# FFN weights turned by DMA transposes in place of TensorE matmuls, in an attention + gated FP4 FFN block on eight cores

## Chip, cores, metric

One Trainium2 chip, all eight NeuronCores, one launch. Each core takes half of the query tokens of one of four sequences (four 128-token tiles of its eight, 512 queries) and the keys and values of all 1024 tokens; nothing passes between cores. The metric is the device time of the slowest core, in microseconds; 2% is about what counts as a difference.

## The reference

```
xn  = layernorm(x)                                      # x: 4 x 1024 x 512
q, k, v = split(xn @ Wqkv + bqkv)                       # 16 heads of 32
a   = softmax(q k^T / sqrt(32) + alibi_causal) @ v
s   = a @ Wo + bo
# FP4 weights: 8 codes in an int32, one f16 scale for 128 inputs and one output
w_gu, w_down = table[codes] * scales                    # 2816 x 512, 512 x 1408
h   = silu(xn @ w_gate^T) * (xn @ w_up^T)
y   = h @ w_down^T;  y = y / rms(y)
out = x + s * silu(y)
```

All is f32 in the reference. The kernel carries each operand of a product as two f16 halves (high, and low = value - high) and adds three products (high*high, high*low, low*high).

## The kernel before

**Layout.** The FFN weights come as codes with the output on the partitions, and a product needs them with the input on the partitions, so each 128x128 block must be turned. The work on weights is cut into 35 turns, called dec d: each has one group of 128 inputs of up to four tiles of 128 outputs. They belong to nine batches, six of gate and up (four turns each; those of the last have two blocks, the others four) and three of down (4, 4 and 3 turns of four blocks). Turns 0 to 3 are made in the prologue, turns 4 to 34 in the loop, one a step, at the steps 2 to 5, 8 to 15, 22 to 25, 29 to 32, 34 to 37, 39 to 42 and 44 to 46 (`dec_at`). The first product that reads batch 0 is gate 0 at step 0; batch 1 is first read at step 11, batch 2 at 22, batch 3 at 33, batch 4 at 39, batch 5 at 45, the down batches from step 48 on.

**How a turn is made before.** VectorE unpacks the codes of a batch to fp8 bits (`decode`, two halves of three instructions each). GpSimd lays the scales on diagonals: identity times scales (`lay_scales`, four for each batch). TensorE multiplies codes by diagonals, which turns and scales a block at once, into one of two PSUM banks pt (`turn_weights`, line 677). Those banks are a ring of units in a fixed order (`unit`), shared with the transposes of x, of the probabilities and of the output; a unit waits for the readers of the unit two before it. Of 35 turns, 16 are read from PSUM by ScalarE (high half, line 848) and by VectorE (low half, line 1021). The other 19 are "staged": ScalarE copies PSUM to f32 in SBUF (line 885) and takes the high half from there (888), and GpSimd subtracts (533).

**Order of work.** There is no scheduler at run time: each engine has one instruction stream written out by hand, and they meet at semaphores. The prologue follows the list `PROLOGUE`: layernorm and transposes of x (x 0 to 7), v products (v 0 to 7), the first q/k projections (qk 0, 1, 2) and dec 0 to 3. Then come scores 0 and 1 and a loop of 66 steps (s = 0 to 65). A step has the scores of step s + 2 (heads x four query tiles = 64 of them), the transposes of the probabilities of s - 1, the products with values of s - 2, and one to three pieces of the projections and the FFN from `PLAN`, a list that spreads them evenly. Gate 0 starts in step 0. After the loop comes the output projection (line 775).

**SP's queue** issues all DMAs, in order. After the loads of inputs it copies, for each head, q (four DMAs) and k (four) from the projection's layout to the one that the scores need. Head 0's q loads wait for the low halves of qk 0 and 1 (GpSimd, line 525), its k loads for qk 2. From head 2 on the loads wait for all scores of the head two before.

## Time and profile before

| | |
|---|---|
| median of 3 runs | 279.7 us (261.86 to 298.67) |
| the profiled execution | 261.16 us |
| its span on the slowest core (core 6) | 259.4 us (other cores 256.9 to 259.3) |
| busy: TensorE / its weight loads | 245.8 us / 146.3 us |
| busy: VectorE, ScalarE, GpSimd | 196.7, 175.3, 123.8 us |

The span goes from the first to the last instruction of a core; the profiled execution's own time includes what lies around it. PE is TensorE's products, PEld its weight loads, DVE VectorE, ACT ScalarE, POOL GpSimd, SPq the time for which SP's queue is held by an issue. L677 is line 677.

### The profile page before, as it was taken

The page shows a single profiled execution, that of the slowest core. Times are in us where ns is not written, and L with a number is a line of the kernel's source. Part 1 is how long each engine was busy: PE and PEld are TensorE (multiplying, and loading weights), DVE is VectorE, ACT ScalarE, POOL GpSimd, SP SyncE. Part 2 cuts the span into 40 slices and gives each one's busy share as a digit, 9 for nine tenths or more (in the row PEclk, how much of TensorE's full clock was granted, in tenths as well). Part 3 has the DMA queues.
Part 4 walks back from the last instruction along what each step waited for, and adds up shares of the span by engine and source line. Part 5 has one row for each costly group of instructions (what it writes and reads, how often), then busy time and mean ns, then how long its engine had stood idle before and what let it go on. Part 6 is the DMA issues. An engine that isn't in the chain of part 4 may idle for free.

```text
span 259.4 us, 5488 instructions; the slowest of 8 cores (256.9 to 259.4 us)
## 1 busy us (share of the span) xinstructions
PE 245.8 (95%) x1945; PEld 146.3 (56%) x1945; DVE 196.7 (76%) x432; ACT 175.3 (68%) x314; POOL 123.8 (48%) x143
## 2 busy tenths in 40 slices
PE   7889999699897999999999999999999999999993
PEld 2445544266564666656666666666666656666541
DVE  4688895467799998777878879897879668777344
ACT  3434458358978798866887887968686668678220
POOL 2024888706758266733144864656141140305783
PEclk9999999889999999999999999999999999999998
DMA  6899102220202020232011020202042110500004
GB/s 181 228 307 292 53 0 61 61 53 11 63 0 65 0 54 12 67 101 53 18 48 45 16 54 10 55 14 58 6 128 111 44 50 14 162 3 1 4 0 162
DMA packets 14795, 17.28 MB, mean 67 GB/s; under 512 B 3120, under 2 KB 9392, under 8 KB 14640
## 3 DMA queue, kind: packets, MB, share of 16 engines
q1 hardware_dynamic: 14768, 16.93, 23.4%
q8 instruction: 16, 0.26, 0.4%
q14 instruction: 11, 0.09, 0.1%
HBM read 9.58 MB, written 1.05 MB: 41 GB/s over the span
## 4 chain that ended last, share of the span: by engine, by line
PE 82%; ACT 5%; issue 3%; DVE 3%; DMA 3%; POOL 2%; SPq 1%; POOLq 0%; ACTq 0%; DVEq 0%
PE work L656 47%; PE pt L648 14%; PE ops L761 7%; PE longs L741 4%; DMA h_region<-in_wqkv 3%; PE pt L677 3%; PE longs L775 2%; PE shorts L741 2%; POOL wgu_sb L533 1%; ACT wqkv_sb L841 1%; ACT pt_sb L848 1%; PE work L775 1%; PE shorts L775 1%; ACT tf L860 1%; PE work L694 1%
## 5 line engine op out<-in xcount | busy, mean ns | idle before, releaser
L1021 DVE SCALAR_TENSOR_TENSOR pt_sb<-pt,pt_sb 128x512 f16<-128x512 f32 (+1 forms) x96 | 54.8, 597 | 27.8 <-ACT pt_sb L848 27.5
L656 PE MATMUL work<-xT,wgu_sb 128*128 128x512 f16 x264 | 65.4, 383 | 2.2 <-POOL wgu_sb L533 2.2
L848 ACT ACTIVATE pt_sb<-pt 128x512 f16<-128x512 f32 (+1 forms) x96 | 46.5, 518 | 17.1 <-PE pt L648 17.0
L872 ACT ACTIVATE scores_sb<-scores_sb,mn 128x256 f32<-128x256 f32 (+1 forms) x64 | 52.8, 825 | 2.5 <-DVE mn L1075 2.4
L648 PE MATMUL pt<-ident,scores_sb 128*128 128x128 f32 x320 | 46.4, 275 | 0.7 <-ACT x_region L885 0.4
L552 POOL TENSOR_TENSOR x_region<-ident,scales_in 128x512 f16<-128x512 f16 (+2 forms) x36 | 34.5, 968 | 22.5 <-DVE code_bits L1052 15.7
L648 PEld LDWEIGHTS pt<-ident,scores_sb 128*128 128x128 f32 x320 | 37.5, 142 | 12.7 <-issue 3.6
L656 PEld LDWEIGHTS work<-xT,wgu_sb 128*128 128x128 f16 x264 | 23.9, 99 | 24.0 <-issue 3.4
L656 PE MATMUL work<-xT,wqkv_sb 128*128 128x512 f16 x144 | 35.1, 379 | 0.0
L1075 DVE CUSTOM_DVE_ANT_0 scores_sb<-longs,dist 128x1024 f32<-128x1024 f32 (+1 forms) x32 | 34.6, 1081 | 0.0
L656 PE MATMUL work<-wqkv_sb,h_region 128*128 128x512 f16 x132 | 31.4, 379 | 0.0
L761 PEld LDWEIGHTS ops<-vals,pt_sb 128*128 128x128 f16 x640 | 28.0, 97 | 4.5
L761 PE MATMUL ops<-vals,pt_sb 128*128 128x66 f16 x640 | 29.8, 193 | 0.0
L575 POOL TENSOR_TENSOR h_region<-th,h_region 128x512 f16<-128x512 f32 x11 | 12.7, 1158 | 34.5 <-ACT h_region L920 34.5
L656 PE MATMUL work<-wqkv_sb,xT 128*128 128x512 f16 x84 | 19.1, 379 | 1.1 <-DVE xT L1019 1.1
L656 PEld LDWEIGHTS work<-xT,wqkv_sb 128*128 128x128 f16 x144 | 13.1, 97 | 12.1
L525 POOL TENSOR_TENSOR qk_nat<-tf,qk_nat 128x512 f16<-128x512 f32 x12 | 14.8, 1232 | 10.5 <-ACT qk_nat L867 10.4
L1075 DVE CUSTOM_DVE_ANT_0 scores_sb<-shorts,dist 128x256 f32<-128x256 f32 (+1 forms) x32 | 17.5, 547 | 3.0 <-PE shorts L741 3.0
L656 PEld LDWEIGHTS work<-wqkv_sb,h_region 128*128 128x128 f16 x132 | 12.0, 98 | 11.6
L741 PE MATMUL longs<-k,q 128*128 128x512 f16 x64 | 17.7, 359 | 0.0
L533 POOL TENSOR_TENSOR wgu_sb<-x_region,wgu_sb 128x512 f16<-128x512 f32 (+1 forms) x14 | 15.7, 1123 | 2.7 <-ACT wgu_sb L888 2.7
L563 POOL TENSOR_TENSOR xo<-ored,rsum 128x128 f32<-128x128 f32 x16 | 6.7, 421 | 20.0 <-DVE ored L1084 19.9
(88 smaller groups left out, 338.1 us busy)
## 6 DMA issues: line engine op xcount, KB each, us to landing
k<-qk_nat SPq DMA_DIRECT2D x64, 64.0 KB, 2.0
h_region<-in_wqkv SPq DMA_DIRECT2D x12, 256.0 KB, 7.5
q<-qk_nat SPq DMA_DIRECT2D x64, 32.0 KB, 1.8
x_region<-in_x SPq DMA_DIRECT2D x6, 256.0 KB, 8.1
x_region<-in_wo SPq DMA_DIRECT2D x1, 1024.0 KB, 4.9
x_region<-in_x SPq DMA_DIRECT2D x1, 1024.0 KB, 5.1
out<-x_region SPq DMA_DIRECT2D x4, 256.0 KB, 2.1
code_region<-in_gu_packed SPq DMA_DIRECT2D x1, 704.0 KB, 9.1
```

The source lines that it names most:

```text
L525: nc.gpsimd.tensor_tensor(qk_nat[:, buf, 1, cols], tf[:, i % 2, :], qk_nat[:, buf, 0, cols], ALU.subtract).then_inc(qk_lo, 1)
L533: nc.gpsimd.tensor_tensor(lo, staged[:, n % 2, 0:dec_width(d)], hi, ALU.subtract).then_inc(dec_lo, 1)
L552: nc.gpsimd.tensor_tensor(diag[k % 2][:, q * n * P:(q + 1) * n * P].rearrange("p (b e) -> p b e", b=n), ident16[:, :].unsqueeze(1).broadca ...
L575: nc.gpsimd.tensor_tensor(hT[i][:, 1, :], th[:, i % 2, :], hT[i][:, 0, :], ALU.subtract).then_inc(h_lo, 1)
L648: mm = nc.tensor.transpose(pt[u % 2][:, i * P:(i + 1) * P], source(i), ident[:, :])
L656: mm = nc.tensor.matmul(dst, *terms[i], start=(i == 0), stop=(i == n - 1))
L741: mm = nc.tensor.matmul(slots[s % 2][:, c:e], q4[:, h % 2, i * P:(i + 1) * P], k4[:, h % 2, c:e], start=True, stop=True)
L761: mm = nc.tensor.matmul(dst, pt_sb[:, place, c, b * P:(b + 1) * P], vals[:, t, h, :], start=(t == 0 and c == 0), stop=(t == 2 * i + 1 and ...
L848: nc.scalar.activation(dst, src, ACT.Copy, scale=scale).then_inc(unit_hi, 1)
L872: nc.scalar.activation(scores_of[n], scores_of[n], ACT.Exp, bias=mn[:, s % 4:s % 4 + 1], scale=-1.0).then_inc(exp_done, 1)
L1021: nc.vector.scalar_tensor_tensor(out=dst, in0=src, scalar=scale, in1=hi, op0=ALU.mult, op1=ALU.subtract).then_inc(unit_lo, 1)
L1075: nc.vector.tensor_tensor_reduce(scores_of[n], slots[s % 2][:, 0:WIDTH[n]], dist[:, S - WIDTH[n]:S], -SLOPES[s // QT] / QK_SCALE ** 2, 3e3 ...
```

## The change

TensorE no longer turns weights. GpSimd multiplies codes (fp8, every second byte) by scales (now f32, converted once) into a staged f32 row block in SBUF (`dec_scaled`). ScalarE copies the high half to a row buffer, and VectorE (turns 0 to 3 and the even ones) or GpSimd (the odd ones) subtracts for the low half (`dec_to_lo`). SP then issues one DMA transpose of the whole row buffer, 128 x 1024 f16 = 256 KB, to the weights' place (`turn_weights`; two smaller ones for each turn of batch 5), one step after the high half. There are four row buffers; ScalarE waits for the transpose four turns back. The diagonals, the f16 identity and the turns' units in the PSUM ring are gone.

In the prologue, decode(0, 1) goes ahead of the readings of v 4, x 6 and x 7 on VectorE, dec 0 to 3 move up, decode(1, 0) and (1, 1) come behind them, and v 7 on TensorE moves behind scores 0 and 1. GpSimd converts the scales and makes the products of dec 0 to 3 among the low halves of qk 0 and 1, with the bias after all of these. SP's order is turn 0, turn 1, q of head 0, turn 2, turn 3, k of head 0, q and k of head 1. In the loop, SP's loads for head s // 4 + 2 come at the steps s = 1, 5, 9, ..., ahead of the turn of that step. ScalarE takes h's high half one step later (`halve_h`).

```diff
-STAGED = 1
+ROWS = 4
...
-                ("qk", 0), ("v", 4), ("x", 6), ("x", 7), ("v", 5), ("qk", 1), ("dec", 0), ("qk", 2), ("dec", 1),
-                ("dec", 2), ("v", 6), ("dec", 3), ("v", 7)]
+                ("qk", 0), ("v", 4), ("x", 6), ("x", 7), ("dec", 0), ("v", 5), ("dec", 1), ("qk", 1), ("dec", 2),
+                ("dec", 3), ("qk", 2), ("v", 6), ("v", 7)]
...
+    LO_BY_DVE = [d<4 or d%2==0 for d in range(DECS)]
...
+        dec_rows = [x_region[:, n * 512:(n + 1) * 512].bitcast(F16).rearrange("p (c n) -> p c n", c=2) for n in range(ROWS)]
...
+            def turn_weights(d):
+                k = batch_of[d]
+                kind, first, no, _ = batches[k]
+                g = d - first_dec[k]
+                if d == first_dec[k] and RING <= k < GU_BATCHES:
+                    sp.wait_ge(work_full, number["up", 2 * (k - RING) + 1] + 1)
+                if d == first_dec[GU_BATCHES]:
+                    sp.wait_ge(work_full, number["qk", 3 * GROUPS - 1] + 1)
+                sp.wait_ge(*lo_made(d))
+                if kind == "gu" and no < 4:
+                    for c in range(2):
+                        sp.dma_start_transpose(wgu_sb[:, k % RING, g, c, 0:no * P].rearrange("p (t f) -> p t f", f=P),
+                                               dec_rows_of(d, c)).then_inc(dec_turned[d % ROWS], 16)
+                    return
+                turned = wgu_sb[:, k % RING, g, :, :] if kind == "gu" else wdn_sb[:, first + g, :, :]
+                sp.dma_start_transpose(turned.rearrange("p c (t f) -> p (c t) f", f=P),
+                                       dec_rows[d % ROWS].rearrange("p c n -> p (c n)")
+                                       ).then_inc(dec_turned[d % ROWS], 16)
+
+            turn_weights(0)
+            turn_weights(1)
+            load_queries(0)
+            turn_weights(2)
+            turn_weights(3)
+            load_keys(0)
+            load_queries(1)
+            load_keys(1)
+            for s in range(STEPS):
+                if s % QT == 1 and s // QT + 2 < HEADS:
...
+                    load_queries(h)
+                    load_keys(h)
+                if s - 1 in dec_at:
+                    turn_weights(dec_at[s - 1])
...
+            def dec_scaled(d):
+
+                pool.wait_ge(codes, batch_of[d] + 1)
+                if d == 0:
+                    pool.wait_ge(scales_done, 1)
+                    pool.wait_ge(unit_full, unit["x", 5] + 1)
+                if d >= 2:
+                    pool.wait_ge(*lo_made(d - 2))
+                made, scales = dec_blocks(d)
+                nc.gpsimd.tensor_tensor(staged[:, d % 2, 0:dec_width(d)].rearrange("p (t n) -> p t n", n=P), made,
+                                        scales, ALU.mult).then_inc(dec_made, 1)
...
-                    diag[k % 2][:, q * n * P:(q + 1) * n * P].rearrange("p (b e) -> p b e", b=n),
-                    ident16[:, :].unsqueeze(1).broadcast_to([P, n, P]),
-                    scales_in[:, scale_at[k] + q * n:scale_at[k] + (q + 1) * n].unsqueeze(2).broadcast_to([P, n, P]),
-                    ALU.mult).then_inc(diag_done, 1)
+                pool.wait_ge(dec_hi, d + 1)
+                nc.gpsimd.tensor_tensor(dec_rows_of(d, 1), staged[:, d % 2, 0:dec_width(d)], dec_rows_of(d, 0),
+                                        ALU.subtract).then_inc(dec_lo[0], 1)
             def head_out(h):
@@ -597,28 +634,24 @@
                 token_scales(j)
                 if j >= 5:
                     normalise(tiles[-1])
+            pool.wait_ge(scales_loaded, 32)
+            nc.gpsimd.tensor_scalar(scales_f32[:, :], scales_in[:, :], DEC_SCALE, None, ALU.mult).then_inc(scales_done, 1)
+            dec_scaled(0)
+            dec_scaled(1)
+            dec_scaled(2)
+            qk_to_lo(0)
+            dec_scaled(3)
+            qk_to_lo(1)
+            qk_to_lo(2)
             pool.wait_ge(bias_in, 16)
             nc.gpsimd.tensor_scalar(bv_sb[:, :], bv_sb[:, :], V_SCALE, None, ALU.mult).then_inc(bias_done, 1)
-            for q in range(4):
-                lay_scales(0, q)
-            qk_to_lo(0)
-            qk_to_lo(1)
-            dec_to_lo(0)
-            qk_to_lo(2)
-            dec_to_lo(1)
-            lay_scales(1, 0)
-            dec_to_lo(2)
-            lay_scales(1, 1)
-            dec_to_lo(3)
-            lay_scales(1, 2)
-            lay_scales(1, 3)
             for s in range(LAST + 1):
+                if s - 1 in dec_at and not LO_BY_DVE[dec_at[s - 1]]:
+                    dec_to_lo(dec_at[s - 1])
+                if s + 1 in dec_at:
+                    dec_scaled(dec_at[s + 1])
...
-                if s in diag_at:
-                    lay_scales(*diag_at[s])
-                if s in dec_at:
-                    dec_to_lo(dec_at[s])
...
-            def turn_weights(d):
-
-                k, u = batch_of[d], unit["dec", d]
-                g = d - first_dec[k]
-                _, _, no, ng = batches[k]
-                pe.wait_ge(codes, k + 1)
-                pe.wait_ge(diag_done, 4 * (k + 1))
-                unit_free(u)
-                for b in range(no):
-                    block = b * ng + g
-                    codes_of = code_bits[:, k % 2, block, :, :].bitcast(F8).rearrange("p q b -> p (q b)")[:, 0:256:2]
-                    mm = nc.tensor.matmul(pt[u % 2][:, b * P:(b + 1) * P], codes_of,
-                                          diag[k % 2][:, block * P:(block + 1) * P], start=True, stop=True)
-                mm.then_inc(unit_full, 1)
...
-            for kind, i in PROLOGUE:
+            for kind, i in PROLOGUE[:-1]:
...
             scores(1)
+            piece(*PROLOGUE[-1])
...
+                act.wait_ge(dec_made, d + 1)
+                if d >= ROWS:
+                    act.wait_ge(dec_turned[d % ROWS], turned_count(d - ROWS))
+                else:
+                    act.wait_ge(unit_full, unit["x", 3] + 1)
+                nc.scalar.copy(dec_rows_of(d, 0), staged[:, d % 2, 0:dec_width(d)]).then_inc(dec_hi, 1)
...
+                for kind, i in ENDED[s - 1] if s else []:
+                    halve_h(kind, i)
...
-            nc.vector.tensor_copy(ident16[:, :], ident[:, :]).then_inc(ident16_done, 1)
             decode(0, 0)
+            decode(0, 1)
             prologue_lo("v", 4)
             prologue_lo("x", 6)
             prologue_lo("x", 7)
-            decode(0, 1)
+            dec_to_lo(0)
             prologue_lo("v", 5)
+            dec_to_lo(1)
+            w_to_lo(1, 0)
+            dec_to_lo(2)
+            dec_to_lo(3)
             decode(1, 0)
             decode(1, 1)
-            w_to_lo(1, 0)
             prologue_lo("v", 6)
             w_to_lo(1, 1)
-            prologue_lo("v", 7)
...
+                if s in dec_at and LO_BY_DVE[dec_at[s]]:
                     dec_to_lo(dec_at[s])
```

## Rows read from the trace of the kernel before

**Rows 1.** The page: span, and busy time of each engine with its share.
```profile
span 259.4 us, 5488 instructions; the slowest of 8 cores (256.9 to 259.4 us)
...
PE 245.8 (95%) x1945; PEld 146.3 (56%) x1945; DVE 196.7 (76%) x432; ACT 175.3 (68%) x314; POOL 123.8 (48%) x143
```

**Rows 2.** The page: the chain that ended last, its share by engine and line.
```profile
PE work L656 47%; PE pt L648 14%; PE ops L761 7%; PE longs L741 4%; DMA h_region<-in_wqkv 3%; PE pt L677 3%; PE longs L775 2%; PE shorts L741 2%; POOL wgu_sb L533 1%; ACT wqkv_sb L841 1%; ACT pt_sb L848 1%; PE work L775 1%; PE shorts L775 1%; ACT tf L860 1%; PE work L694 1%
```

**Rows 3.** Stretches: length; busy PE, PEld, DVE, ACT, POOL (count); granted clock; DMA share, GB/s.
```profile
36.00:48.50 12.50, 9.89 (x57) 4.58 (x56) 8.92 (x13) 9.45 (x17) 11.37 (x11) 1.00 0.19 47
...
48.50:66.00 17.50, 17.44 (x127) 10.00 (x127) 10.44 (x24) 10.85 (x19) 6.79 (x7) 0.90 0.15 37
...
66.00:82.00 16.00, 13.65 (x118) 8.65 (x119) 14.23 (x33) 13.54 (x25) 11.41 (x13) 1.00 0.17 42
...
100.00:125.00 25.00, 25.00 (x224) 15.92 (x222) 19.36 (x46) 19.65 (x36) 11.99 (x16) 1.00 0.22 58
```

**Rows 4.** Timeline of PE, 36 to 82 us: start, us, instruction, [idle before it].
```profile
36.68 0.38 PE L677 MATMUL pt<-x_region,code_bits 128*128 128x128 f16 x4 [0.33 <-issue]
...
36.90 2.75 PE L656 MATMUL work<-xT,wqkv_sb 128*128 128x512 f16 x12
...
42.75 2.75 PE L656 MATMUL work<-wqkv_sb,xT 128*128 128x512 f16 x12
...
45.60 0.28 PE L741 MATMUL shorts<-k,q 128*128 128x256 f16 x1
...
48.52 2.39 PE L656 MATMUL work<-xT,wgu_sb 128*128 128x512 f16 x8 [2.20 <-POOL wgu_sb L533]
```

**Rows 5.** The chain in order of time: start, us, what.
```profile
55.55 1.73 PE work L656 x8
...
244.58 1.94 PE shorts L775 x9
```

**Rows 6.** Timeline of all engines, 30 to 54 us: POOL's low halves of qk 0 and 1.
```profile
36.54 2.51 POOL L525 TENSOR_TENSOR qk_nat<-tf,qk_nat 128x512 f16<-128x512 f32 x2
```

**Rows 7.** Who waited for whom: us in total, times, longest.
```profile
PE pt L677 <- DVE wgu_sb L1021: 2.1, 2, 1.6
...
SPq L488 <- POOL qk_nat L525: 14.4, 1, 14.4
```

**Rows 8.** Groups by line and form, whole span: shapes, count | busy, mean ns | idle.
```profile
L677 PE MATMUL pt<-x_region,code_bits 128*128 128x128 f16 x132 | 12.9, 218 | 2.8 <-DVE wgu_sb L1021 2.1 <-issue 0.3
...
L552 POOL TENSOR_TENSOR x_region<-ident,scales_in 128x512 f16<-128x512 f16 x28 | 28.8, 1040 | 20.8 <-DVE code_bits L1052 14.0 <-DVE code_bits L1057 5.8 <-PE pt L648 0.9
...
L885 ACT ACTIVATE x_region<-pt 128x512 f32<-128x512 f32 x17 | 10.1, 596 | 3.3 <-PE pt L677 3.1
...
L533 POOL TENSOR_TENSOR wgu_sb<-x_region,wgu_sb 128x512 f16<-128x512 f32 x12 | 14.4, 1198 | 2.7 <-ACT wgu_sb L888 2.7
...
L1010 DVE SCALAR_TENSOR_TENSOR wqkv_sb<-h_region,wqkv_sb 128x512 f16<-128x512 f32 x12 | 8.2, 704 | 1.7 <-ACT wqkv_sb L841 1.7
...
L593 POOL TENSOR_TENSOR x_region<-x_region,tf 128x512 f32<-128x512 f32 x4 | 5.1, 1272 | 0.3
```

**Rows 9.** Timeline of SP's queue, 0 to 100 us: time the queue is held by issues.
```profile
1.63 0.43 SPq L454 DMA_DIRECT2D ident<-in_const_ident  x1
...
4.00 3.62 SPq L442 DMA_DIRECT2D x_region<-in_x  x4
...
7.65 2.05 SPq L450 DMA_DIRECT2D h_region<-in_wqkv  x2
...
15.97 8.71 SPq L450 DMA_DIRECT2D h_region<-in_wqkv  x6
...
41.69 2.49 SPq L497 DMA_DIRECT2D k<-qk_nat  x4
```

**Rows 10.** DMA issues: KB each, median us from issue to landing.
```profile
k<-qk_nat SPq DMA_DIRECT2D x64, 64.0 KB, 2.0
...
out<-x_region SPq DMA_DIRECT2D x4, 256.0 KB, 2.1
```

More of the change, by code:

```diff
@@ L196, in gated_attention_ffn @@
     bits_at = {bits_from[k] + 2 * h: (k, h) for k in range(2, len(batches)) for h in range(2)}
-    diag_at = {bits_from[k] + q: (k, q) for k in range(2, len(batches)) for q in range(4)}
     dec_at = {dec_from[k] + g: first_dec[k] + g for k in range(1, len(batches)) for g in range(batches[k][3])}
-    assert len(dec_at) == DECS - first_dec[1] and len(diag_at) == 4 * (len(batches) - 2)
+    assert len(dec_at) == DECS - first_dec[1]
     unit = {}
     for item in PROLOGUE:
-        if item[0] in ("x", "dec"):
+        if item[0] == "x":
             unit[item] = len(unit)
@@ L314, in gated_attention_ffn @@
         ident_in = sem("ident_in")
-        ident16_done = sem("ident16_done")
         small_in = sem("small_in")
@@ L426, in dec_width, with dec_rows_of, lo_made, turned_count @@
             return batches[batch_of[d]][2] * P
-        def dec_dst(d):
+        def dec_rows_of(d, c):
+            return dec_rows[d % ROWS][:, c, 0:dec_width(d)]
+        def lo_made(d):
+            return dec_lo[LO_BY_DVE[d]], sum(LO_BY_DVE[e] == LO_BY_DVE[d] for e in range(d + 1))
+        def turned_count(d):
+            return 16 * sum(1 + (dec_width(e) < 4 * P) for e in range(d % ROWS, d + 1, ROWS))
+        def dec_blocks(d):
             k = batch_of[d]
-            kind, first, _, _ = batches[k]
             g = d - first_dec[k]
-            return [wgu_sb[:, k % RING, c, g, 0:dec_width(d)] if kind == "gu" else wdn_sb[:, c, first + g, :]
-                    for c in range(2)]
+            _, _, no, ng = batches[k]
+            made = code_bits[:, k % 2, 0:no * ng, :, :].bitcast(F8).rearrange("p (t g) q b -> p g t (q b)", g=ng)[:, g, :, 0:256:2]
+            at = scale_at[k]
+            scales = scales_f32[:, at:at + no * ng].rearrange("p (t g) -> p g t", g=ng)[:, g, :]
+            return made, scales.unsqueeze(2).broadcast_to([P, no, P])
         block = ctx.enter_context(nc.Block())
@@ L491, in _, with load_keys @@
                                  ).then_inc(q4_in[h % 2], 16)
+            def load_keys(h):
+                g, j = divmod(h, HPG)
+                rows = slice(DH * j, DH * j + DH)
+                places = [slice(DH * quarter, DH * quarter + DH) for quarter in range(4)]
                 for quarter in (0, 2, 1, 3):
@@ L727, in piece @@
                         ([hT[k][:, c, i * P:(i + 1) * P] for c in range(2)],
-                         [wdn_sb[:, c, k, :] for c in range(2)]) for k in range(FT)], part, parts)
+                         [wdn_sb[:, k, c, :] for c in range(2)]) for k in range(FT)], part, parts)
                 if part == parts - 1:
@@ L957, in _ @@
             prologue_hi("v", 3)
-            for item in PROLOGUE[8:]:
+            for item in PROLOGUE[8:-1]:
                 prologue_hi(*item)
```

120 lines of the change are left out of this document (38 added, 82 removed).

## Prediction

> **What bounds the kernel now.** I read the page's shares first, then the chain that ended last, then a table of stretches, and only then single instructions. The reader is to see in [rows 1] that TensorE is busy 95% of a span of 259.4 us and that GpSimd is the emptiest engine, at 48%. The chain [rows 2] goes through TensorE almost throughout, and 3% of it is line 677, the very matmuls that the change takes away. The stretches [rows 3] say where such a cut pays: from 100 us on TensorE is busy 25.00 of 25.00 us, so there each nanosecond taken from it shortens the kernel. Between 66 and 82 us it is not alone: TensorE 13.65, VectorE 14.23 and ScalarE 13.54 of 16.00 us. Between 36 and 48.5 us it is busy for 9.89 of 12.50 us only, and waits for data. So the change has to be summed in three places: the dense part, the mixed part, and the end of the prologue.
>
> My sum is made against the profiled execution, 261.16 us, whose slowest span is 259.4 us. It agrees with the lowest of the three runs shown (261.86), not with their median (279.7); the forecast is for an execution like the profiled one. About 2% of it, 5.2 us, is what a measurement here can tell from no change.
>
> **Removed: the turning matmuls (gain 6.4 us).** A turn of four starts at 36.68 and the next product starts at 36.90 [rows 4]: 0.22 us of TensorE, although each of the four is listed with 218 ns [rows 8], because they overlap. There are 132 in 35 turns. Turns 0 to 3 lie in the prologue, where TensorE waits anyway, and I give them nothing. Of the other 31, batch 5 has two blocks each in its four turns: 27 x 0.22 + 4 x 0.11 = 6.4 us. With them goes the PSUM traffic: a turn no longer takes a place in the ring of two pt banks, and the stalls of TensorE in front of a turn, 2.1 us in two places [rows 7], lose their instruction. VectorE was late there with its own work, and the next transposes of probabilities would ask for the same engine. I take half, 1.0 us, with bounds of 0 and 2.1.
>
> **ScalarE, VectorE, GpSimd (0).** ScalarE read a staged turn twice, the first time in 596 ns [rows 8], and 19 of the 35 are staged; now all 35 have one copy. With the second reading at the same price this saves about 11 us of busy time, worth nothing where TensorE is full and contained in the 1.0 us where it is not. VectorE subtracted 16 low halves from PSUM and now subtracts 20 from SBUF, at some 704 ns by the nearest row with two SBUF inputs (line 1010, [rows 8]); the four more are all in the prologue. GpSimd loses 36 products of identity and scales (1040 ns for the full form) and 19 subtractions (1198 ns), and gets 35 products of codes and scales and 15 subtractions. The trace has no product that reads 8-bit codes at every second byte and writes f32. Its bounds are 1040 (all 16-bit) and 1272 ns (all f32, line 593) [rows 8]; I take 1.2 us, nearest to the f32 end since the output is f32. Then GpSimd's total is 35 x 1.2 + 15 x 1.2 = 60 us in place of 57, over 200 us: hidden behind TensorE, whose loop step lasts (244.58 - 48.52) / 66 = 2.97 us [rows 4, 5]. It would show only above some 2 us an instruction, when a step with a product, a subtraction and its other work no longer fits.
>
> **Added: one DMA transpose a turn, on SP's queue.** Each moves 256 KB from 128 partitions, so 35 of them about 9 MB on engines that are busy a tenth or two of the time after the prologue [rows 3]. Two prices are unknown: T, the time for which SP's queue is held, and the time to landing. For T the nearest rows [rows 9] are 0.43 us for a plain small load, 3.62 / 4 = 0.90 us for loads of 128 rows of 2 KB, and 8.71 / 6 = 1.45 us for loads of 512 rows of 512 bytes. A transpose of 128 x 1024 elements is 1024 rows of 256 bytes. If T grows with rows from 0.90, at (1.45 - 0.90) / 384 a row, it is 2.2 us; at the slope of an earlier pair of the same loads, 2.05 / 2 = 1.02, it is 1.2 us. I take 1.7. The lower end is 0.43; the upper end is eight times one short issue, 8 x 0.62 = 5.0 us (2.49 for four, [rows 9]), if each block of 128 x 128 is an issue of its own. To landing the rows say 2.1 us for 256 KB from a quiet queue and 2.0 us for a k load [rows 10].
>
> In the loop the landing is covered: the order of work puts the last turn of batch 1 at step 5 and its first use at step 11, and later batches have six steps or more. Only batch 0 is close. ScalarE also halves h one step later, and GpSimd, which waits for that, has its next product of codes a step nearer to its need; h is first used at step 48 and its last tile at step 52, two steps behind. I price this at 0; if GpSimd gets a whole step late, one step of 3 us is what it could cost.
>
> **Moved: the end of the prologue (loss 3.8 us).** SP's order is now turn 0, turn 1, the q loads of head 0, turn 2, turn 3, the k loads of head 0. The q loads still wait for the second low half of qk on GpSimd, which ended at 39.05 (36.54 + 2.51) [rows 6], and I leave that time as it is: GpSimd now has four products of codes ahead of it, 4 x 1.2 = 4.8 us, where it had four of scales, 4 x 1.04 = 4.2 us [rows 8], and gets free of the bias; if it is late all the same, each us goes straight into the sum. SP started these loads at 39.14, after 14.4 us of waiting [rows 7], and the k loads at 41.69 [rows 9]. Now two transposes come between, so the first k load starts at 41.7 + 2T; the fourth starts 3 x 0.62 = 1.9 us later and lands 2.0 us after that [rows 10]: scores 0 at 45.6 + 2T. (With T = 0 this gives 45.6, as in [rows 4].) Then come the two score steps, 0.7 us, and v 7, 2.6 us (42.75 to 45.34), which stood before them and now fills part of the gap, and gate 0 starts at 48.9 + 2T. It started at 48.52, after a wait of 2.20 us for GpSimd's low half [rows 4]. The loss is 0.4 + 2T = 3.8 us at T = 1.7; its bounds are 1.3 (T = 0.43) and 10.4 (T = 5.0). The later end of decode 1 on VectorE, and v 6 behind it, lie in the same gap: if that cover is gone because T is small, they cost up to a us. Transposes 2 and 3 must land by 48.9 + 2T, having been issued by 41.7 + 2T: that allows 7 us.
>
> **The clock (loss 0.9 us).** On the profiled core TensorE did little between 45.6 and 48.5, its first eight products then took 2.39 us where eight take 1.73 later [rows 4, 5], and the stretch was granted 0.90 of full speed [rows 3]: 0.10 x 17.5 = 1.75 us lost, by a share of time at the lower of its two levels (1.2 in place of 2.4 GHz). The new gap is longer: v 6 ended at 42.53 and ends 1.0 us earlier without three turns (0.66) and the wait of 0.33 ahead of the first [rows 4], and scores 0 start at 49. The slowest core pays already, so the added cost lies between 0 and another 1.75; I take 0.9.
>
> Sum: 261.2 - 6.4 - 1.0 + 3.8 + 0.9 = 258.5 us.
>
> **Rivals.**
> *Cheap transposes.* With T at 0.9 or less and the stalls of TensorE gone whole: 261.2 - 6.4 - 2.1 + 2.2 + 0 = 254.9 us. For it: the queue's rows for 128-partition loads. Against: none of them makes 1024 pieces.
>
> *SP's queue becomes the bound.* In steps 29 to 46 there are 15 turns and 4.5 heads of loads of 5.0 us each; 18 steps are 53.5 us, so SP can give a turn (53.5 - 22.4) / 15 = 2.1 us. Head loads have 5 steps from the step of their issue to their first use, less 7 us of issue and landing: 8 us of slack, which spread over 15 turns makes 2.6 us. From T = 2.6 us on, loads of q and k come late and scores wait, and ScalarE, which may not write a row buffer before the transpose four turns back has landed, waits with them. At T = 3: 45 + 22.4 - 53.5 - 8 = 5.9 us there, 24 + 10 - 24 - 8 = 2.0 us in steps 8 to 15, the prologue 6.4 and the clock 0.9: 261.2 - 7.4 + 15.2 = 269 us. At T = 4: 20.9 + 10 + 8.4 + 0.9 = 40 us, or 294 us. For it: nothing in the trace issues so many pieces. Against: 1.45 us is the dearest issue shown.
>
> *A price for each block.* At T = 5.0: 75 + 22.4 - 53.5 - 8 = 35.9 us late in steps 29 to 46, 18 in steps 8 to 15, 10.4 in the prologue, 0.9 for the clock: 261.2 - 7.4 + 65.2 = 319 us. The Trainium skill, "VectorE: DVE Perf Modes", The three transpose paths, gives 390 ns for a 128x128 transpose on TensorE and 1309 ns on the DMA path, and advises TensorE where PSUM is a good destination; eight such in a row would be an estimated 10.5 us a turn, and a time beyond even this rival. No row here shows a DMA transpose. The skill's "DMA: Bandwidth & Descriptors", section Latency and other measured facts, states 261 GB/s for one kernel; by an estimate from that, 256 KB pass in 1.0 us, and the sum stays at my forecast.
>
> *The product of codes and scales is slow, or VectorE binds.* At 2.5 us or more GpSimd holds up codes, copies and h's low halves, and in the 66 to 82 us stretch, where VectorE and ScalarE are nearly as full as TensorE, there is no room to catch up; the gain of 7.4 us shrinks to 2 to 4: 261 to 267 us.
>
> **How the numbers follow.** Forecast (T between 1.0 and 2.6: 257.1 to 260.3 us by the sum, 255 to 263 with the bounds of the stalls, the clock and GpSimd): 0.42, of it 0.06 below 256.0. Cheap transposes (253 to 256.5): 0.14, of it 0.10 below 256.0. SP's queue (262 to 295): 0.26, of it 0.21 above 266.4. A price for each block: 0.10, all above. Slow product: 0.08, of it 0.03 above 266.4. Faster by over 2%: 0.16; within 2%: 0.50; slower: 0.34. The range goes from 253.5, the cheap end, to 288, which leaves out the block rival and the far end of SP's queue, under 2 in 10 together. The likeliest case's own range is 255 to 263.
>
> **What the changed profile would show.** No line of turning matmuls, and 0.22 us less between neighbouring products in each old turn's step. SP's rows for the transposes give T; with T near 1.7 scores 0 start at 49 and gate 0 at 52.3, with TensorE's wait in front of scores 0 put down to the k loads. From 100 us on TensorE is still full. I am wrong if SP's queue shows transposes of 2.6 us or more, if TensorE waits for q or k in the loop, if ScalarE waits for a transpose four turns back, or if a transpose takes over 7 us to land.

## The result, and the profile after

The changed kernel takes 265.9 us (median of 4 executions, 265.1 at the lowest); its ratio to the kernel before is 1.0166, with a 95% interval of 1.0144 to 1.0188. The profiled execution took 265.49 us where that of before took 261.16. Forecast was 258.5 us: a gain of 2.7 us, where 4.3 us were lost. The loss is under the 2% that count as a difference, but the interval is clear of no change. Timed a second time, on another chip, the same program came out at 1.0109 [1.0047, 1.0172].

In some executions the cores of one die, sometimes of both, run at a lower granted clock and take some 277 us or more; these are left out of every ratio, and three experiments below that had one other execution or none (e2, e3, e4) are read from the six, four and four cores of their profiled execution that were not so.

The page of the changed kernel, its span, busy times and chain, answers to [rows 1, 2]:

```profile
span 263.7 us, 5253 instructions; the slowest of 8 cores (259.2 to 263.7 us)
...
PE 241.6 (92%) x1813; PEld 141.7 (54%) x1813; DVE 206.5 (78%) x435; ACT 166.2 (63%) x295; POOL 121.9 (46%) x139
...
PE work L687 38%; PE pt L679 13%; PE ops L774 5%; PE longs L754 3%; DVE pt_sb L1029 3%; DVE scores_sb L1078 2%; DVE x_region L1136 2%; PE longs L788 2%; PE shorts L754 2%; PE longs L805 2%; DVE code_bits L1060 1%; DMA x_region<-in_x 1%; ACT pt_sb L858 1%; SPq L521 1%; DVE code_bits L1057 1%
```

The 132 turning matmuls are gone (1945 to 1813) and TensorE is busy 4.2 us less. But the chain is TensorE for 67% only, and VectorE has come into it with five lines: the low halves of the probabilities (L1029), the row maxima of the scores (L1078), the low halves of the weights (L1136) and the unpacking (L1060, L1057). VectorE is busy 9.8 us longer, with three instructions more. That is the first thing to explain.

The stretches answer to [rows 3] (length; busy PE, PEld, DVE, ACT, POOL with counts; granted clock; DMA share, GB/s):

```profile
36.00:48.50 12.50, 6.49 (x31) 2.74 (x28) 8.36 (x13) 5.33 (x9) 8.59 (x7) 0.85 0.53 107
48.50:66.00 17.50, 16.68 (x93) 8.66 (x94) 9.51 (x21) 8.69 (x15) 1.70 (x2) 0.82 0.24 57
66.00:82.00 16.00, 14.89 (x136) 9.23 (x135) 14.84 (x34) 14.59 (x27) 9.17 (x11) 1.00 0.48 85
82.00:100.00 18.00, 14.53 (x117) 8.85 (x116) 17.97 (x36) 12.46 (x23) 11.69 (x13) 1.00 0.51 87
100.00:125.00 25.00, 23.00 (x190) 14.56 (x189) 20.26 (x44) 16.60 (x30) 11.29 (x14) 0.93 0.43 100
```

The stretch from 82 to 100 us was this in the kernel before:

```profile
82.00:100.00 18.00, 17.50 (x164) 10.94 (x163) 16.46 (x36) 15.30 (x28) 10.17 (x12) 1.00 0.12 30
```

There are two losses. The first is before 66 us: TensorE is emptier and its clock lower (0.85 and 0.82, where [rows 3] had 1.00 and 0.90). The second is between 82 and 125 us. Up to 100 us VectorE is busy for 17.97 of 18.00 us (16.46 before) while TensorE is busy for 14.53 (17.50 before), and after 100 us TensorE, full before, is busy for 23.00 of 25.00.

TensorE's timeline at the end of the prologue answers to [rows 4]:

```profile
39.73 2.75 PE L687 MATMUL work<-wqkv_sb,xT 128*128 128x512 f16 x12
49.33 0.39 PE L754 MATMUL shorts<-k,q 128*128 128x256 f16 x1 [6.84 <-DMA k<-qk_nat]
...
50.37 5.01 PE L687 MATMUL work<-wqkv_sb,xT 128*128 128x512 f16 x12
55.22 1.03 PE L687 MATMUL work<-xT,wgu_sb 128*128 128x512 f16 x4
```

Scores 0 start at 49.33 (45.60 before), behind an idle wait of 6.84 us for k. The twelve matmuls of v 7 that follow take 5.01 us (3.6 to 5.1 on the eight cores); the same twelve for v 6, ahead of the wait, took 2.75. SP's queue over this time, and the transposes over the whole span:

```profile
34.51 4.09 SPq L521 DMA_TRANSPOSE wgu_sb<-x_region  x2
40.10 2.52 SPq L491 DMA_DIRECT2D q<-qk_nat  x4
42.67 2.69 SPq L521 DMA_TRANSPOSE wgu_sb<-x_region  x2
45.41 2.49 SPq L503 DMA_DIRECT2D k<-qk_nat  x4
```

```profile
L521 SPq DMA_TRANSPOSE wgu_sb<-x_region x20: 1231/1291/2237, 34.5 to 140.7; - x20
...
DMA to landing us min/median/max: 3.1/3.3/5.0
```

T, the time for which a transpose holds the queue, is 1.29 us in the median, and it lands after 3.3 us. The two between the q and the k loads take 2.69 us together. Who waits in the loop answers to [rows 7]:

```profile
PE shorts L754 <- DVE mn L1078: 6.9, 5, 2.0
```

TensorE waits for VectorE's row maxima (mn), 6.9 us in five places; before, the same wait came once, for 0.2 us:

```profile
PE shorts L741 <- DVE mn L1075: 0.2, 1, 0.2
```

Why VectorE is late shows on a single step. First VectorE, then GpSimd on core 7 of the changed kernel (start, us):

```profile
90.92 1.25 DVE L1053 TENSOR_SCALAR code_bits<-code_region 128x256 uint32<-128x256 uint32 x1
92.20 1.28 DVE L1060 SCALAR_TENSOR_TENSOR code_bits<-raised,code_bits 128x256 uint32<-128x256 uint32 x1
...
98.41 1.29 DVE L1060 SCALAR_TENSOR_TENSOR code_bits<-code_region,code_bits 128x256 uint32<-128x256 uint32 x1
99.73 1.27 DVE L1065 TENSOR_SCALAR code_bits<-code_bits 128x512 uint32<-128x512 uint32 x1
100.92 1.63 DVE L1136 TENSOR_TENSOR x_region<-x_region 128x512 f16<-128x512 f32 x1
```

```profile
90.81 1.20 POOL L592 TENSOR_TENSOR x_region<-x_region 128x512 f16<-128x512 f32 x1
92.15 1.05 POOL L587 TENSOR_TENSOR x_region<-code_bits,scales_f 128x512 f32<-128x512 fp8e5 x1
...
98.37 1.05 POOL L587 TENSOR_TENSOR x_region<-code_bits,scales_f 128x512 f32<-128x512 fp8e5 x1
99.38 1.34 POOL L575 TENSOR_TENSOR qk_nat<-tf,qk_nat 128x512 f16<-128x512 f32 x1
100.67 1.33 POOL L592 TENSOR_TENSOR x_region<-x_region 128x512 f16<-128x512 f32 x1
```

Then VectorE, and below it GpSimd, in the like step of the kernel before, on the same core:

```profile
88.80 0.28 DVE L1045 TENSOR_SCALAR code_bits<-code_region 128x256 uint32<-128x256 uint32 x1
89.12 0.42 DVE L1052 SCALAR_TENSOR_TENSOR code_bits<-raised,code_bits 128x256 uint32<-128x256 uint32 x1
89.46 0.68 DVE L1021 SCALAR_TENSOR_TENSOR wgu_sb<-pt,wgu_sb 128x512 f16<-128x512 f32 x1
```

```profile
87.58 1.15 POOL L533 TENSOR_TENSOR wgu_sb<-x_region,wgu_sb 128x512 f16<-128x512 f32 x1
89.62 2.04 POOL L552 TENSOR_TENSOR x_region<-ident,scales_in 128x512 f16<-128x512 f16 x2 [0.89 <-DVE code_bits L1052]
```

Read the two engines side by side. Before, GpSimd was idle from 88.73 to 89.62, waiting for this very unpacking, and VectorE's instructions took 0.28 and 0.42 us. After, each starts beside a GpSimd instruction and ends only behind it. At 90.92 this is 0.16 us behind (92.17 and 92.01), and for the other three: 92.20 + 1.28 = 93.48, GpSimd's 92.15 + 1.05 = 93.20; 98.41 + 1.29 = 99.70, GpSimd's 99.42; 99.73 + 1.27 = 101.00, GpSimd's 100.72: 0.28 us each time. The low half took 0.68 us before, reading PSUM; now both inputs are in SBUF, and beside GpSimd it takes 1.63. Over all eight cores of the changed kernel, L1060 has a median of 1.26 us beside GpSimd (68 instructions) and 0.43 alone (76). L1136 has 0.93 and 0.68, while L1029, which reads PSUM and SBUF, has 0.68 either way.

This isn't new with the change. In the kernel before, on core 6, an unpacking instruction took three times its 0.42 us beside GpSimd's low halves of [rows 6]:

```profile
36.76 1.26 DVE L1052 SCALAR_TENSOR_TENSOR code_bits<-raised,code_bits 128x256 uint32<-128x256 uint32 x1
```

Over its whole span the 128x256 forms of L1045, L1049 and L1052 had means of 461 to 569 ns; the same forms have 556 to 790 now. The change made such meetings more frequent and brought the low halves into them.

The Trainium skill has this rule: "GPSIMD Engine Reference", Key points, says that GpSimd shares its SBUF interfaces with VectorE and contends with VectorE instructions in a 2-port mode or with two SBUF inputs; "SBUF — State Buffer", SBUF: two separate sides, adds that whoever starts first holds the pair for its whole instruction. The trace agrees with both, by the ends just behind GpSimd's above and by L1029. I had not weighed it.

### The profile page after: what moved, and what is told of

It is laid out like the page before. It is cut to its first block, busy times and chain, and to the rows that moved or that the text cites. A ratio compares the mean times of both kernels' runs of the same rounds, so it can differ in the third digit from the quotient of the medians.

```text
span 263.7 us, 5253 instructions; the slowest of 8 cores (259.2 to 263.7 us)
## 1 busy us (share of the span) xinstructions
PE 241.6 (92%) x1813; PEld 141.7 (54%) x1813; DVE 206.5 (78%) x435; ACT 166.2 (63%) x295; POOL 121.9 (46%) x139
## 3 DMA queue, kind: packets, MB, share of 16 engines
HBM read 9.58 MB, written 1.05 MB: 40 GB/s over the span
## 4 chain that ended last, share of the span: by engine, by line
PE 67%; DVE 16%; issue 5%; ACT 4%; SPq 3%; DMA 2%; POOL 1%; DVEq 0%; ACTq 0%; POOLq 0%
PE work L687 38%; PE pt L679 13%; PE ops L774 5%; PE longs L754 3%; DVE pt_sb L1029 3%; DVE scores_sb L1078 2%; DVE x_region L1136 2%; PE longs L788 2%; PE shorts L754 2%; PE longs L805 2%; DVE code_bits L1060 1%; DMA x_region<-in_x 1%; ACT pt_sb L858 1%; SPq L521 1%; DVE code_bits L1057 1%
## 5 line engine op out<-in xcount | busy, mean ns | idle before, releaser
L1029 DVE SCALAR_TENSOR_TENSOR pt_sb<-pt,pt_sb 128x512 f16<-128x512 f32 (+1 forms) x96 | 54.6, 596 | 21.2 <-ACT pt_sb L858 20.9
L687 PE MATMUL work<-xT,wgu_sb 128*128 128x512 f16 x264 | 63.0, 379 | 0.0
L587 POOL TENSOR_TENSOR x_region<-code_bits,scales_f 128x512 f32<-128x512 fp8e5 (+1 forms) x35 | 36.6, 1051 | 28.2 <-DVE x_region L1136 25.1
L1078 DVE CUSTOM_DVE_ANT_0 scores_sb<-longs,dist 128x1024 f32<-128x1024 f32 (+1 forms) x32 | 34.6, 1081 | 0.3 <-PE longs L754 0.3
L754 PE MATMUL shorts<-k,q 128*128 128x256 f16 (+1 forms) x32 | 10.7, 333 | 13.7 <-DVE mn L1078 6.9
L892 ACT CAST x_region<-x_region 128x512 f16<-128x512 f32 (+1 forms) x35 | 20.7, 595 | 2.8 <-POOL x_region L587 2.6
L687 PE MATMUL work<-wqkv_sb,xT 128*128 128x512 f16 x84 | 21.4, 411 | 1.1 <-DVE xT L1027 1.1
L1078 DVE CUSTOM_DVE_ANT_0 scores_sb<-shorts,dist 128x256 f32<-128x256 f32 (+1 forms) x32 | 17.5, 548 | 4.4 <-PE shorts L754 4.4
```

Source lines behind the costliest of these rows:

```text
L587: nc.gpsimd.tensor_tensor(staged[:, d % 2, 0:dec_width(d)].rearrange("p (t n) -> p t n", n=P), made, scales, ALU.mult).then_inc(dec_made, 1)
L687: mm = nc.tensor.matmul(dst, *terms[i], start=(i == 0), stop=(i == n - 1))
L754: mm = nc.tensor.matmul(slots[s % 2][:, c:e], q4[:, h % 2, i * P:(i + 1) * P], k4[:, h % 2, c:e], start=True, stop=True)
L892: nc.scalar.copy(dec_rows_of(d, 0), staged[:, d % 2, 0:dec_width(d)]).then_inc(dec_hi, 1)
L1029: nc.vector.scalar_tensor_tensor(out=dst, in0=src, scalar=scale, in1=hi, op0=ALU.mult, op1=ALU.subtract).then_inc(unit_lo, 1)
L1078: nc.vector.tensor_tensor_reduce(scores_of[n], slots[s % 2][:, 0:WIDTH[n]], dist[:, S - WIDTH[n]:S], -SLOPES[s // QT] / QK_SCALE ** 2, 3e3 ...
```

## The experiments

Times of the kernels with their ratios are in one table. For "start of step s" I took, on each core read, the start of VectorE's row maximum of score step s, and the difference of the medians to the kernel before; "loop" is the end less step 2. Each experiment is an edit of the changed kernel; each ratio is to the kernel before on the same chip, and the other columns are in us.

| kernel | ratio [95%] | step 0 | step 2 | end | loop |
|---|---|---|---|---|---|
| the change | 1.0166 [1.0144, 1.0188] | +2.3 | +4.8 | +3.2 | -1.6 |
| the same, again (e9) | 1.0109 [1.0047, 1.0172] | +2.1 | +4.0 | +1.8 | -2.2 |
| keys first (e1) | 1.0003 [0.9982, 1.0025] | -0.4 | +1.9 | -0.2 | -2.1 |
| gap filled (e2) | none | +1.9 | +2.2 | +0.6 | -1.6 |
| small products (e3) | 0.991, one execution | +2.1 | +4.3 | -3.2 | -7.5 |
| plain copies (e4) | 1.012, one execution | +1.2 | +3.1 | +0.8 | -2.3 |
| low halves on GpSimd (e5) | 0.9985 [0.9961, 1.0009] | +2.6 | +4.7 | -0.1 | -4.8 |
| low halves on VectorE (e6) | 1.0009 [0.9983, 1.0036] | +2.4 | +4.9 | +1.1 | -3.8 |
| unpacking later (e7) | 0.9977 [0.9959, 0.9996] | +2.5 | +4.6 | -0.8 | -5.4 |
| joined (e8) | 0.9800 [0.9764, 0.9836] | -0.4 | 0.0 | -4.2 | -4.2 |
| joined, halves on GpSimd (e10) | 0.9811 [0.9770, 0.9851] | -0.7 | -0.3 | -5.0 | -4.7 |
| VectorE's halves at odd steps (e11) | 1.0049 [1.0029, 1.0069] | +2.2 | +4.8 | +1.0 | -3.8 |
| product behind (e12) | 1.0071 [1.0042, 1.0101] | +2.3 | +5.1 | +2.1 | -3.0 |

My sum had -7.4 in the loop. The repeat, e9, says how well rows of this table hold: 1.4 us at the end, 0.6 in the loop. It ran beside e10 and e11 only.

**The k loads of head 0 ahead of transposes 2 and 3.**

```diff
             load_queries(0)
+            load_keys(0)
             turn_weights(2)
             turn_weights(3)
-            load_keys(0)
```

> The changed kernel, with the k loads of head 0 ahead of transposes 2 and 3 on SP's queue. Theory A (the loss is the gap in front of scores 0 with the low clock behind it, and VectorE held up by GpSimd in the loop): scores 0 start about 2.7 us earlier (two transposes of 1.34 us), the stretch at the low clock gets shorter, and the time falls by 3 to 5 us, to 0.999 to 1.005 of the kernel before. Theory B (the transposes hold SP's queue, and the loop waits for q and k or for row buffers): the loop's waits take back what the prologue gains, and the ratio stays at 1.012 or above.

1.0003, and step 0 comes 2.7 us earlier than in the changed kernel: the two transposes that no longer stand in front of k, 2.69 us. TensorE's timeline:

```profile
45.31 0.40 PE L754 MATMUL shorts<-k,q 128*128 128x256 f16 x1 [4.10 <-DMA k<-qk_nat]
...
46.35 4.98 PE L687 MATMUL work<-wqkv_sb,xT 128*128 128x512 f16 x12
```

TensorE is still idle for 4.10 us, and v 7 still takes 4.98 on this core. So the queue's part and the clock's part are separate.

**The wait in front of scores 0 filled with 24 matmuls on constants** (their result goes nowhere).

```diff
+            for _ in range(24):
+                nc.tensor.matmul(longs[:, 0:512], pt_sb[:, 0, 0, 0:P], pt_sb[:, 0, 0, :], start=True, stop=True)
             scores(0)
```

> The changed kernel, with 24 matmuls on constants (5.2 us at full clock, written to a bank that scores 1 overwrite) in the gap in front of scores 0. Theory A: scores 0 start where they did, but v 7, which took 5.0 us in place of 2.6, runs at full clock; the time falls by 2.4 to 3.4 us, to 1.004 to 1.008. Rival: the low clock comes from something else, or VectorE sets the pace behind it anyway; then the time does not move (1.015 or above).

There is no ratio for this run. The six cores read have spans of 257.3 to 259.8 us. Core 0:

```profile
40.97 5.34 PE L812 MATMUL longs<-pt_sb 128*128 128x512 f16 x24
47.97 0.28 PE L754 MATMUL shorts<-k,q 128*128 128x256 f16 x1 [1.66 <-DMA k<-qk_nat]
...
48.52 2.75 PE L687 MATMUL work<-wqkv_sb,xT 128*128 128x512 f16 x12
```

With 1.66 us idle instead of 6.84 the same twelve matmuls take 2.75 us. On all six cores v 7 takes 2.75 us. From step 0 to step 2 the loss is 0.3 us in place of 2.5. What came after 7 us of waiting ran at the lower of the two levels, and that cost some 2.2 us.

**GpSimd's products of codes and scales cut to 8 of 128 columns, from turn 4.**

```diff
+                cols = P if d < 4 else 8
+                nc.gpsimd.tensor_tensor(staged[:, d % 2, 0:dec_width(d)].rearrange("p (t n) -> p t n", n=P)[:, :, 0:cols],
+                                        made[:, :, 0:cols], scales[:, :, 0:cols], ALU.mult).then_inc(dec_made, 1)
```

> The changed kernel, with GpSimd's products of codes and scales from turn 4 on made for 8 of each block's 128 columns, so the weights of the later batches are wrong; everything else is as it was. Theory A: VectorE's unpacking and low halves no longer lie beside a GpSimd instruction of 1.05 us, they fall back to some 0.3 to 0.7 us, TensorE's waits for row maxima (6.9 us on the profiled core) go, and the time falls by 4 to 5 us, to 0.997 to 1.002. Theory B: nothing in the loop hangs on these products, and the ratio stays within 0.4% of 1.017.

The one time is 259.17 us against 261.4, so 0.991: below what either theory had. The loop gains 7.5 us. Core 5, stretches, and then two of VectorE's unpacking forms and the small product:

```profile
82.00:100.00 18.00, 16.68 (x142) 9.93 (x140) 17.90 (x36) 14.14 (x26) 9.49 (x15) 1.00 0.62 102
100.00:125.00 25.00, 25.00 (x217) 15.73 (x217) 20.33 (x49) 19.08 (x35) 8.85 (x14) 1.00 0.44 103
```

```profile
L588 POOL TENSOR_TENSOR x_region<-code_bits,scales_f 128x32 f32<-128x32 fp8e5 x27 | 7.3, 274 | 27.0 <-DVE x_region L1137 25.6 <-DVE code_bits L1066 0.4
...
L1061 DVE SCALAR_TENSOR_TENSOR code_bits<-raised,code_bits 128x256 uint32<-128x256 uint32 x7 | 3.9, 556 | 0.2
...
L1061 DVE SCALAR_TENSOR_TENSOR code_bits<-code_region,code_bits 128x256 uint32<-128x256 uint32 x7 | 3.2, 453 | 0.2
```

TensorE is full again from 100 us on. The two forms of unpacking take 556 and 453 ns in the mean; in the changed kernel they are these:

```profile
L587 POOL TENSOR_TENSOR x_region<-code_bits,scales_f 128x512 f32<-128x512 fp8e5 x31 | 34.0, 1101 | 28.0 <-DVE x_region L1136 25.1 <-DVE code_bits L1065 1.9
...
L1136 DVE TENSOR_TENSOR x_region<-x_region 128x512 f16<-128x512 f32 x18 | 15.6, 872 | 1.7 <-ACT x_region L892 1.7
...
L1060 DVE SCALAR_TENSOR_TENSOR code_bits<-raised,code_bits 128x256 uint32<-128x256 uint32 x7 | 5.5, 790 | 0.2
...
L1060 DVE SCALAR_TENSOR_TENSOR code_bits<-code_region,code_bits 128x256 uint32<-128x256 uint32 x7 | 4.8, 684 | 0.2
```

No work was taken from VectorE, and its instructions became shorter. The loop now gains about what I forecast, and the full products of GpSimd undo it. That the two numbers agree so well is in part luck: here GpSimd is busy for 98.0 us, less than the 123.8 of the kernel before, so this run takes away more than the change added.

**Plain copies in place of the transposes** (nothing is turned).

```diff
-                sp.dma_start_transpose(turned.rearrange("p c (t f) -> p (c t) f", f=P),
-                                       dec_rows[d % ROWS].rearrange("p c n -> p (c n)")
+                sp.dma_start(turned.rearrange("p c n -> p (c n)"), dec_rows[d % ROWS].rearrange("p c n -> p (c n)")
```

> The changed kernel, with each DMA transpose replaced by a plain copy of the same 256 KB to the same place, so the FFN weights are not turned and its output is wrong. Theory A: the transposes cost only their time on SP's queue ahead of the k loads, (1.34 - 0.9) x 2 = 0.9 us, so the ratio falls to about 1.013 and the loop's waits for row maxima stay. Theory B (transposes hold the queue for 1.7 to 2.6 us in the loop and collide with it): those waits go, and the ratio falls to 1.000 or below.

The one time is 264.48 us or 1.012, as theory A had it. A copy of 256 KB lands in 2.4 us. The loop's gain stays at 2.3 us: that the DMA transposes, and how long that takes, isn't what the loop lacks. Only in the prologue does it show, 1.1 us at step 0.

**Low halves all on GpSimd, or all on VectorE, in the loop.**

```diff
-    LO_BY_DVE = [d<4 or d%2==0 for d in range(DECS)]
+    LO_BY_DVE = [d<4 for d in range(DECS)]
```

The second of the two has True for every d.

> The changed kernel, with all low halves from turn 4 on subtracted by GpSimd (16 more of some 1.2 us there, 16 fewer of 0.87 us on VectorE). Theory A1 (VectorE is the engine that is late in the loop, because its own work grew): the waits for row maxima shrink, and the ratio falls to 1.004 to 1.012. Theory A2 (the loss is made by any GpSimd instruction that lies beside VectorE's unpacking, or by GpSimd being late): GpSimd is fuller, the waits stay or grow, and the ratio is 1.016 or above.

> The changed kernel, with all low halves subtracted by VectorE (15 more of 0.7 to 0.9 us there, 15 fewer of 1.2 us on GpSimd). Theory A1: VectorE is later by 10 to 13 us of work in a loop where it is already full in places, and the ratio rises to 1.025 or above. Theory A2: fewer GpSimd instructions collide with the unpacking, VectorE's other work shortens by about as much as it gets, and the ratio stays at 1.010 to 1.018.

0.9985 and 1.0009. Both are better than the alternation, and both theories missed: a total of work on VectorE that binds would have made the second worse by more than 1%. It is busy there for 208.9 us, more than ever, and yet the unpacking form L1053 has a mean of 294 ns, where the changed kernel had 556:

```profile
L1053 DVE TENSOR_SCALAR code_bits<-code_region 128x256 uint32<-128x256 uint32 x7 | 2.1, 294 | 0.0
```

So the reading "VectorE has too much to do" falls. But e5 doesn't bear out the simple reading of the collisions either. There the unpacking is held up for at least as long as in the changed kernel, and the time falls all the same:

```profile
L1060 DVE SCALAR_TENSOR_TENSOR code_bits<-raised,code_bits 128x256 uint32<-128x256 uint32 x7 | 5.5, 785 | 0.2
L1060 DVE SCALAR_TENSOR_TENSOR code_bits<-code_region,code_bits 128x256 uint32<-128x256 uint32 x7 | 5.6, 802 | 0.2
```

What e5 takes away are VectorE's 16 subtractions in the loop. What remained was how its work and GpSimd's fall together in a step.

**Unpacking of batches 4 and 5 later.** `DN_LOAD` keeps the down weights' unpacking at step 28; their codes are loaded four steps later.

```diff
-DN_LOAD = 12
+DN_LOAD = 8
...
+            if k == 4:
+                bits_from[k] = dec_from[k - 1] + 4
```

> The changed kernel, with batches 4 and 5 unpacked on VectorE at steps 16 to 22, where no turn is made, in place of steps 12 to 18 (turns 12 to 15 are made at 12 to 15). GpSimd's work at steps 12 to 15 is what it was. If the collision of unpacking with GpSimd's products makes the stall there, VectorE's waits at steps 12 to 16 (1.9 and 2.0 us before two scores, 2.6 us against the kernel before) go, and the time falls by 2 to 3.5 us, to 1.003 to 1.009. If GpSimd being late with products makes it, the stall stays and the ratio is 1.014 or above.

0.9977, better than expected. TensorE's waits for row maxima in front of the short scores fall from 6.9 to 3.2 us, with VectorE as busy as before (205.0 us):

```profile
PE shorts L756 <- DVE mn L1080: 3.2, 4, 1.6
```

**VectorE's low halves at odd steps,** so that they spread differently over the steps.

```diff
+    dec_step = {d: s for s, d in dec_at.items()}
+    LO_BY_DVE = [d < 4 or dec_step[d] % 2 == 1 for d in range(DECS)]
```

> The changed kernel, with VectorE's low halves at the odd steps, whatever the turn's number, and GpSimd's at the even ones; the counts stay about as they are. At even steps VectorE has the two-unit probabilities, the wide row maximum and the unpacking, at odd ones none of the three. If the heaping of VectorE's work in even steps is what costs, the ratio falls to 1.000 to 1.008, as with all low halves on one engine. If the taking of turns between the engines costs by itself (each waits for the other's low half two turns back), it stays at 1.014 or above.

1.0049, waits of 2.9 us for the same maxima in place of 6.9. The same number of subtractions, give or take one, in other steps takes more than half of these waits away. In time it is 1.2% against the first timing of the changed kernel, but 0.6% against the repeat e9, made beside it, and there the two intervals overlap.

**The narrow product of e3, and behind it a full one that nobody waits for.** The full product of two f32 inputs goes to a spare buffer.

```diff
+                if d >= 4:
+                    n = dec_width(d)
+                    nc.gpsimd.tensor_tensor(spare[:, 0:n].rearrange("p (t n) -> p t n", n=P),
+                                            dist[:, 0:n].rearrange("p (t n) -> p t n", n=P), scales, ALU.mult
+                                            ).then_inc(spare_done, 1)
```

> The kernel with the narrow products (so weights of later batches are wrong), but right behind each narrow product GpSimd makes a full one, 128 x 512 f32, of data that nobody waits for, into a spare place. So the product that ScalarE waits for is early, as in the narrow-product run (0.991), while GpSimd is as full as in the changed kernel (1.011 to 1.017). If an occupied GpSimd beside VectorE's SBUF instructions makes the loop's loss, the waits for row maxima come back (some 5 to 7 us on a core) and the ratio is 1.008 to 1.017. If late products make it, the waits stay gone and the ratio is 0.990 to 0.995.

```profile
PE shorts L766 <- DVE mn L1090: 4.5, 3, 2.0
PE longs L766 <- DVE mn L1090: 1.5, 2, 1.0
```

1.0071, just under the range of the theory of occupancy. In e3 the data of a turn were early and GpSimd was free; here they are early (ScalarE waits 0.7 us in all for products, 2.6 us in the changed kernel) and GpSimd is occupied for 1.1 us a turn, and of the loop's 7.5 us only 3.0 are left, close to the changed kernel's 1.6 to 2.2. So it is the occupancy of GpSimd and not the lateness of the product itself that costs most. How much of that is VectorE held up, and how much is GpSimd's next work starting later, this run doesn't part.

**Joined: keys first, 14 constant matmuls in front of scores 0, unpacking later;** and the same with the low halves on GpSimd.

> The changed kernel with three edits: k loads of head 0 ahead of transposes 2 and 3 (measured 1.000 alone), 14 constant matmuls (3.0 us) in what is left of the gap, and batches 4 and 5 unpacked at steps 16 to 22. By theory A, 1.000 less 2.5 us for the unpacking and 1 to 1.7 us for the clock: 0.983 to 0.988 of the kernel before. If the terms don't add, because the same stall takes them, 0.993 to 1.000.

> The three edits that gave 0.980 together, and all low halves from turn 4 on by GpSimd (alone it gave 0.9985 where the changed kernel has 1.017). If moving the unpacking and moving the low halves take away two different parts of VectorE's lateness, 0.965 to 0.973. If both take away the same waits, 0.976 to 0.982. If GpSimd, 16 instructions fuller, becomes late now, above 0.982.

```profile
46.04 0.28 PE L756 MATMUL shorts<-k,q 128*128 128x256 f16 x1 [1.09 <-DMA k<-qk_nat]
...
46.59 2.75 PE L689 MATMUL work<-wqkv_sb,xT 128*128 128x512 f16 x12
```

0.9800 [0.9764, 0.9836], a little better than theory A's range, and 0.9811 [0.9770, 0.9851]. Both beat both kernels; whether the gain over the kernel before is more than 2% stays unclear, since the intervals lie on both sides of it. The rows are from the first: the wait for k is 1.09 us and v 7 takes 2.75. No core of either profiled execution has a mean clock below 0.996. Which engine makes the low halves makes no clear difference any more.

**The changed kernel again,** with the experiments.

> The changed kernel again, unchanged, beside the next two. It should give 1.014 to 1.019 of the kernel before, as when it was first timed; if it gives less, the gains read from the other runs are too large by the difference.

1.0109, half a per cent less than at first and below the expected range, though the two intervals overlap. Against this run the gains of the others are smaller by that much. Those of e1, e5, e6, e7, e8 and e10 stay clear of its interval, e11 and e12 don't.

## Why the prediction was wrong

The kernel got slower where a gain was forecast, because work on VectorE and GpSimd that I had priced at nothing made TensorE wait in the loop. The error on the profiled execution is 265.5 - 258.5 = 7.0 us. On the median core 5.9 of it are the sum of three terms: the end of the prologue up to step 0 (1.5 us better than priced), the clock (1.6 worse, taken as what is lost from step 0 to step 2), the loop (5.8 worse). The slowest core adds 1.1. That the first two cancel, 4.8 us together where 4.7 were priced, is luck.

- **Turning matmuls removed, -6.4, and half the stalls, -1.0.** The matmuls and their waits are gone, and with GpSimd's products cut (e3) the loop gains 7.5 us. In the change itself it gains 1.6 to 2.2. No run measures these two terms alone.
- **ScalarE, VectorE and GpSimd at 0.** This is the step that failed. I compared GpSimd's total with the loop's length, and priced VectorE's low halves at 704 ns, without asking what runs beside them. VectorE's work grew by 9.8 us. 20 low halves take 15.6 + 1.2 = 16.8 us where 16 took 5.5 + 4.1 + 0.8 = 10.4; at the length of one alone they would take 18 x 0.68 + 2 x 0.41 = 13.1, so 3.7 us are waiting. Most of the rest is unpacking that waits out a GpSimd instruction: L1053, L1057 and L1060 of 128x256 take 3.9 + 5.0 + 5.5 + 4.8 = 19.2 us, before 3.2 + 4.0 + 4.0 + 3.9 = 15.1, while the 128x512 form takes 0.9 less. What the runs show in place of 0 is a loop that gains 5.8 us less than forecast: e12 against e3 puts 4.5 us on GpSimd being occupied for a product's length. [rows 3] had VectorE at 14.23 of 16.00 us between 66 and 82. There is no slack for it there, and the prediction said so, but only for a slow product. The product itself was cheaper than the 1.2 us I took: 1.05 us on the core shown, 1.10 in the mean.
- **Transposes on SP's queue.** T is 1.29 us, where I took 1.7 in bounds of 0.43 to 5.0. The rivals of SP's queue as the bound (from 2.6 us on) and of a price per block are out. So is the Trainium skill's 1309 ns for one 128x128 block ("VectorE: DVE Perf Modes", The three transpose paths) when it is taken eight times, an estimated 10.5 us: eight blocks land after 3.3 us together, and the measurement decides. Plain copies land in 2.4 us, so turning adds 0.9.
- **End of the prologue, +3.8.** The form was 2T for scores 0 and 0.4 + 2T for gate 0. With the measured T scores 0 would start 2.6 us later. On TensorE they start 3.0 us later on the median core and 3.7 on the profiled one (2.3 on the median core by VectorE's row maxima, as in the table). The queue's share was right: e1 gives 2.7 us. On the profiled core the rest is GpSimd's second low half of qk, which I had left at 39.05 and which ends at 40.01; the q loads start at 40.10 in place of 39.14. Gate 0 starts at 55.22, where I had 52.3: T was smaller, but GpSimd was late and v 7 ran at the lower clock.
- **The clock, +0.9.** Direction right, too small: from step 0 to step 2 the clock cost 2.2 us (e2), nearly all of it in v 7. On five of the eight cores the clock before was 1.00 from 36 to 66 us, so there the whole loss was new. I took a share of time off the stretch's average, where the row at hand, what eight products took behind a gap, would have priced the first ones at the lower level. On four cores a second stretch, of 3.4 us near 105, comes after the 2.0 us wait for the row maxima.
- **The rivals.** Cheap transposes had T at 0.9 or less and are out. "The product is slow, or VectorE binds", at 261 to 267 us and 0.08, is where the time ended; its second half named the engine and the stretch, though through a product of 2.5 us that doesn't exist. Its chance was too small. Of the four signs of being wrong that I named, all about SP's queue and the transposes, none came: the longest transpose held the queue for 2.24 us and none took over 5.0 us to land. The sign that did fail was TensorE, no longer full from 100 us on.

Still open: how the loop's loss parts between a VectorE held at the SBUF ports and later starts on GpSimd, and why gathering the low halves on either engine (e5, e6) or delaying the unpacking (e7) gives back 1% or more, although e5 leaves the unpacking held up as it was. Whether spreading them (e11) gives back as much is within the scatter.

## What to carry to other kernels

An engine with time to spare in total isn't free: look in the stretch where it is fullest, and ask of each instruction moved there what its operands are and which GpSimd instruction runs beside it. The trace of the kernel before can show the price: here one unpacking instruction of 1.26 us stood in it. A low half taken from PSUM didn't collide with GpSimd; the same subtraction on two SBUF inputs did. And when a change puts a queue's issue in front of what TensorE waits for, price the products behind the gap at the lower clock, not only the gap.

## What the runs showed of the hardware

- A VectorE unpacking instruction of 0.28 or 0.43 us took 1.25 to 1.29 us beside a GpSimd instruction of 1.05 to 1.34 us, and ended 0.16 to 0.28 us behind it; a subtraction of 0.68 us with both inputs in SBUF took up to 1.65 us, and one with an input in PSUM stayed at 0.68 us.
- A transpose of 128 x 1024 f16 elements held SP's queue for 1.29 us and landed after 3.3 us; a plain copy of the same bytes landed after 2.4 us.
- Behind 6.84 us (and still behind 4.10 us) of idle time, twelve 128x512 matmuls took 5.0 us on the slowest core (3.6 to 5.1 on the eight); behind 1.66 and 1.09 us they took 2.75 us.
